# Transposing the attention probabilities with DMA instead of TensorE, in a fused AdaLN, sparse-attention and MoE kernel

### Which function is being tuned?

```python
h = layernorm(x) * (1 + ca) + sa                    # B, S, D = 4, 512, 512
# indexer: 16 heads of 128 decide which 64 keys a row may see
logits = relu(einsum('bthd,bsd->bhts', hadamard(h @ wq_idx), hadamard(h @ wk_idx)))
I = where(causal, einsum('bth,bhts->bts', h @ w_iw, logits), NEG)
vals, idx = top_k(I, 64)
# attention: 16 heads of 128, one shared key and value head
q, k, v = h @ wq, h @ wk, h @ wv
scores = where(valid, einsum('bthd,btkd->bhtk', q, k[idx]) * 128 ** -0.5, NEG)
p = softmax(scores)
o = einsum('bhtk,btkd->bthd', p, v[idx])
x = x + ga * (o.reshape(B, S, 2048) @ wo)
# then: x = x + gb * moe(layernorm(x) * (1 + cb) + sb), 16 routed experts and a shared one
```

### What does the change do?

In the phases beside an indexer (45 looped turns and three first ones, phases 1 to 3) the probabilities are scaled and split into f16 HI and LO in SBUF (`pw`, laid over `xr`), and each half is transposed into `pT` by one DMA of 128x1280 f16 (320 KB). PV then runs two heads behind the scores, per row tile, as 30 matmuls of 128 columns instead of 12 of 128 to 512. GpSimd scales 128x1 reciprocals instead of normalising. The turn's order changes, and so does the phase's end, where PV of the last head runs between parts of the output projection. Phase 4 keeps the old way. The core of the diff:

```diff
@@ -315,6 +329,18 @@
...
                 sp.dma_start(gaB[:], g_d[0, b:b + 1, :].to_broadcast([P, D])).then_inc(s["ga_in"], 16)
+                if b < B - 1:
+                    def transposes(h, b=b):
+                        g = H * b + h
+                        for part, ready in ((HI, "ph_hi"), (LO, "ph_lo")):
+                            sp.wait_ge(s[ready], 4 * g + 4)
+                            if part == HI:
+                                W(sp, s["pv_mm"], 4 * g)
+                            sp.sem_inc(s["spseen"])
+                            sp.dma_start(pT[:, part].rearrange("p (g n) -> p g n", n=P), pw[:, part],
+                                         transpose=True).then_inc(s["pt_in"], 16)
+                    heads(sp, transposes)
+                    sp.wait_ge(s["pt_in"], 32 * H * (b + 1))
                 for t in range(TT):
@@ -349,6 +375,13 @@
...
             for b in range(B):
+                def scaled(h, b=b):
+                    g = H * b + h
+                    for i, t in enumerate(ROWS):
+                        pool.wait_ge(s["rec_ok"], 4 * g + i + 1)
+                        pool.sem_inc(s["pseen"])
+                        pool.tensor_scalar(erecs[:, t:t + 1], erec[:, t:t + 1], SP_, 1.0, ALU.mult, ALU.mult).then_inc(s["recs_ok"], 1)
+
                 def norm(h, b=b):
@@ -356,7 +389,7 @@
...
                                            ALU.mult, ALU.mult).then_inc(s["pn_ok"], 1)
-                heads(pool, norm)
+                heads(pool, scaled if b < B - 1 else norm)
@@ -445,8 +478,19 @@
...
-                    act.wait_ge(s["pt_mm"], 4 * g + settled(i))
+                    act.wait_ge(s["pt_mm"], 4 * (g - H * (B - 1)) + settled(i))
                     act.activation(pT[:, HI, seen(KEYS[i])], TB[i], ACT.Copy, scale=SP_).then_inc(s["pt_hi"], 1)
+
+                def p_hi(h, bs=bs):
+                    g = H * bs + h
+                    if isinstance(h, int) and h == 0:
+                        for t in range(TT):
+                            W(act, x2_out[t], 16 * bs)
+                    W(act, s["pt_in"], 32 * g)
+                    for i, t in enumerate(ROWS):
+                        act.wait_ge(s["recs_ok"], 4 * g + i + 1)
+                        act.activation(pw[:, HI, span(t)], probs[:, span(t)], ACT.Identity,
+                                       scale=erecs[:, t:t + 1]).then_inc(s["ph_hi"], 1)
@@ -499,16 +543,17 @@
...
+                g = H * bs + H - 1
                 if do_idx:
-                    heads(act, body, between)
+                    two_first(act, body, between)
+                    p_hi(H - 1)
+                    o_hi(H - 2, g - 1)
+                    ln_affine(ph + 1)
                 else:
                     last_heads(act, last_body)
-                g = H * bs + H - 1
-                for i in range(TT):
-                    pt_hi(i, g)
+                    for i in range(TT):
+                        pt_hi(i, g)
                 o_hi(H - 1, g)
-                if do_idx:
-                    ln_affine(ph + 1)
                 if ph + 1 < B:
@@ -676,9 +721,17 @@
...
                     k = KEYS[i]
-                    dve.wait_ge(s["pt_hi"], 4 * g + settled(i))
+                    dve.wait_ge(s["pt_hi"], 4 * (g - H * (B - 1)) + settled(i))
                     dve.scalar_tensor_tensor(out=pT[:, LO, seen(k)], in0=TB[i], scalar=SP_, in1=pT[:, HI, seen(k)],
                                              op0=ALU.mult, op1=ALU.subtract).then_inc(s["pt_lo"], 1)
+
+                def p_lo(h, bs=bs):
+                    g = H * bs + h
+                    for i, t in enumerate(ROWS):
+                        dve.wait_ge(s["ph_hi"], 4 * g + i + 1)
+                        dve.scalar_tensor_tensor(out=pw[:, LO, span(t)], in0=probs[:, span(t)],
+                                                 scalar=erecs[:, t:t + 1], in1=pw[:, HI, span(t)],
+                                                 op0=ALU.mult, op1=ALU.subtract).then_inc(s["ph_lo"], 1)
@@ -705,7 +758,8 @@
...
                                 dve.wait_ge(s["g_st"], 32)
-                            W(dve, s["pt_mm"], 4 * gs)
+                            if bs == B - 1:
+                                W(dve, s["pt_mm"], 4 * (gs - H * bs))
                         dve.wait_ge(s["score_mm"], 4 * gs + settled(i))
@@ -716,20 +770,20 @@
...
-                def body(h, bi=bi, bs=bs, pt_lo=pt_lo, o_lo=o_lo, q_lo=q_lo, softmax=softmax):
+                def body(h, bi=bi, bs=bs, p_lo=p_lo, o_lo=o_lo, q_lo=q_lo, softmax=softmax):
                     gi, gs = H * bi + h, H * bs + h
-                    prev = not isinstance(h, int)
                     dve.wait_ge(s["qi_hi"], gi + 1)
...
                                              op0=ALU.mult, op1=ALU.subtract).then_inc(s["qi_lo"], 1)
-                    if prev:
-                        for i in range(TT):
-                            pt_lo(i, gs - 1)
+                    if not at(h, 0):
+                        p_lo(h - 1)
+                    if not at(h, 0, 1):
+                        o_lo(h - 2, gs - 2)
+                    acc(h, bi, 0, at(h, 0))
+                    acc(h, bi, 1, at(h, 0))
                     q_lo(h)
-                    for t in range(TT):
-                        acc(h, bi, t, isinstance(h, int))
-                    if prev:
-                        o_lo(h - 1, gs - 1)
+                    acc(h, bi, 2, at(h, 0))
+                    acc(h, bi, 3, at(h, 0))
                     softmax(h)
@@ -746,20 +800,23 @@
...
+                g = H * bs + H - 1
                 if do_idx:
-                    heads(dve, body, lambda ph=ph: ln_norm(ph + 1))
+                    two_first(dve, body, lambda ph=ph: ln_norm(ph + 1))
+                    p_lo(H - 1)
+                    o_lo(H - 2, g - 1)
+                    ln_lo(ph + 1)
                 else:
                     last_heads(dve, last_body)
-                g = H * bs + H - 1
-                for i in range(TT):
-                    pt_lo(i, g)
-                o_lo(H - 1, g)
-                if do_idx:
-                    ln_lo(ph + 1)
-                if ph + 1 >= B:
+                    for i in range(TT):
+                        pt_lo(i, g)
+                    o_lo(H - 1, g)
+                if ph + 1 >= B and not do_idx:
                     ln_norm(ph + 2)
                 if do_idx:
-                    topk(bi)
+                    topk(bi, lambda g=g, o_lo=o_lo: o_lo(H - 1, g), 5)
+                    if ph + 1 >= B:
+                        ln_norm(ph + 2)
                 if ph + 1 < B:
@@ -876,12 +933,26 @@
...
-                    pe.wait_ge(s["pt_lo"], 4 * g + i + 1)
+                    pe.wait_ge(s["pt_lo"], 4 * (g - H * (B - 1)) + i + 1)
                     k = KEYS[i]
...
                     ins.then_inc(s["pv_mm"], 1)
+
+                def pv_rows(g, bs=bs):
+
+                    pe.wait_ge(s["pt_in"], 32 * (g + 1))
+                    W(pe, s["o_lo"], g)
+                    for t in range(TT):
+                        n = 0
+                        for k in range(t + 1):
+                            for a, c in PASSES:
+                                o = OFF[t] + k * P
+                                ins = pe.matmul(OB[:, tok(t)], vv[:, bs % 2, a, k, :], pT[:, c, o:o + P],
+                                                start=(n == 0), stop=(n == 3 * t + 2))
+                                n += 1
+                    ins.then_inc(s["pv_mm"], 4)
@@ -904,27 +975,21 @@
...
                     gi, gs = H * bi + h, H * bs + h
-                    prev = not isinstance(h, int)
-                    if not prev:
+                    if at(h, 0):
                         if bi == 1:
...
-                    q_project(h, between=(lambda: turn(gs - 1)) if prev else None)
-                    if not prev:
+                    if not at(h, 0, 1):
+                        pv_rows(gs - 2)
+                    if at(h, 0):
                         pe.wait_ge(s["kv_lo"], 3 * bi + 3)
...
                     logit(gi, 1, qiT)
-                    if prev:
-                        pv(0, gs - 1)
-                        pv(1, gs - 1)
+                    q_project(h)
                     logit(gi, 2, qiT)
-                    if prev:
-                        pv(2, gs - 1)
                     logit(gi, 3, qiT)
-                    if prev:
-                        pv(3, gs - 1)
                     scores(h)
@@ -941,17 +1006,6 @@
...
-                if do_idx:
-                    heads(pe, body)
-                    ln_transpose(ph + 1, ph)
-                else:
-                    last_heads(pe, last_body)
-                g = H * bs + H - 1
-                turn(g)
-                for i in range(TT):
-                    pv(i, g)
-
-
                 def out_head(h, start, stop, tiles=range(TT)):
@@ -960,10 +1014,30 @@
...
-                pe.wait_ge(s["o_lo"], H * (bs + 1))
-                out_head(0, True, False)
```

(61 more changed lines are left out.)

### What does the profiler show before the change?

How to read it: one execution, slowest core, us unless ns; L and a number is a source line. 1 busy time by engine, 2 the same in 40 slices (tenths; PEclk the granted TensorE clock), 3 DMA queues, 4 the chain that set the end, 5 groups by cost and what they waited for, 6 DMA issues and landing times. The chain is left out here.

```text
span 2060.5 us, 41049 instructions
## 1 busy us (share of the span) xinstructions
PE 1882.0 (91%) x12896; PEld 1158.2 (56%) x12896; DVE 1410.2 (68%) x3016; ACT 977.9 (47%) x2015; POOL 525.9 (26%) x634
## 2 busy tenths in 40 slices
PE   8468699999999999998997799999999999999995
PEld 6223365545555455554554444488877878774442
DVE  4857776677767776777763644567777777777776
ACT  3143456506554256534652333356666665663331
POOL 1920112101111012101220372133333333334540
PEclk9789799999999999999998899999999999999998
DMA  9580000001000200001002384468887888856765
GB/s 342 210 325 0 0 0 0 0 8 60 0 0 0 67 0 0 0 21 46 0 0 72 134 306 158 178 242 290 284 292 273 286 282 286 289 211 234 262 197 174
DMA packets 92618, 284.77 MB, mean 138 GB/s; under 512 B 9608, under 2 KB 11144, under 8 KB 85392
## 3 DMA queue, kind: packets, MB, share of 16 engines
q1 hardware_dynamic: 68496, 143.51, 20.3%
q0 software_dynamic: 24064, 140.52, 19.2%
HBM read 216.87 MB, written 67.13 MB: 138 GB/s over the span
## 5 line engine op out<-in xcount | busy, mean ns | idle before, releaser
L1749 PE MATMUL fb<-tiles,wp 128*128 128x256 f16 (+3 forms) x3456 | 331.4, 255 | 11.8 <-DVE rhf L1552 10.8
L357 POOL TENSOR_SCALAR probs<-probs,erec 128x512 f32<-128x512 f32 (+3 forms) x256 | 132.0, 535 | 815.2 <-DVE erec L702 815.2
L1749 PEld LDWEIGHTS fb<-tiles,wp 128*128 128x128 f16 (+1 forms) x3456 | 298.6, 106 | 39.6 <-DVE rhf L1552 17.8
L1689 PE MATMUL fb<-wide,wp 128*128 128x512 f16 x1056 | 237.6, 382 | 4.8 <-DVE wp L1479 4.8
L1479 DVE SCALAR_TENSOR_TENSOR wp<-raw,wp 128x2816 f16<-128x2816 f32 (+1 forms) x92 | 203.1, 2208 | 50.6 <-ACT wp L1280 50.6
L779 PE MATMUL PJ<-hT,wide 128*128 128x512 f16 x768 | 177.2, 383 | 19.7 <-DVE iw L587 19.7
L466 ACT ACTIVATE probs<-probs,nmx 128x512 f32<-128x512 f32 (+3 forms) x256 | 140.5, 550 | 107.4 <-DVE nmx L712 107.4
L779 PE MATMUL PJ<-hT,wq 128*128 128x512 f16 x768 | 184.8, 381 | 1.8 <-ACT rl L391 1.8
L1689 PEld LDWEIGHTS fb<-wide,wp 128*128 128x128 f16 x1056 | 103.9, 99 | 131.5 <-DVE wp L1479 5.4
L1280 ACT ACTIVATE wp<-raw 128x2816 f16<-128x2816 f32 (+1 forms) x92 | 167.6, 1822 | 12.6 <-DMA raw<-in_w13s 12.6
L642 DVE SCALAR_TENSOR_TENSOR idx<-rl,iw,idx 128x128 f32<-128x128 f32 x240 | 134.3, 585 | 49.8 <-ACT rl L424 49.8
(11 more groups left out here) (241 smaller groups left out, 3074.4 us busy)
## 6 DMA issues: line engine op xcount, KB each, us to landing
raw<-in_w13s SPq DMA_DIRECT2D x44, 512.0 KB, 4.3
sorted_scratch<-zrow SPq DMA_DIRECT2D x20, 1024.0 KB, 13.2
tiles<-sorted_scratch SPq DMA_DIRECT2D x32, 512.0 KB, 4.5
expert_scratch<-yb SPq DMA_DIRECT2D x32, 512.0 KB, 4.3
raw<-in_w2s SPq DMA_DIRECT2D x44, 256.0 KB, 2.9
xt<-in_x SPq DMA_DIRECT2D x20, 256.0 KB, 4.3
wo<-in_wmod SPq DMA_DIRECT2D x4, 1024.0 KB, 10.6
oT<-in_wqi SPq DMA_DIRECT2D x4, 1024.0 KB, 7.8
```

What stands on the lines that cost most here:

```text
L357: pool.tensor_scalar(probs[:, span(t)], probs[:, span(t)], erec[:, t:t + 1], 1.0, ALU.mult, ALU.mult).then_inc(s["pn_ok"], 1)
L1689: ins = pe.matmul(bank[slot][:], wp13[:, wslot_, a, a0:a0 + P], hT[:, c, k, blk(b)], start=(i == 0), stop=(i == 11))
L1749: ins = pe.matmul(HB[ct][0:m, g, 0:w], wp13[:, u, a, a0:a0 + m], xT[:, u, c * KT + k, 0:w], start=(n == 0), stop=(n == 11))
```

### What were the times without the change?

| | before |
|---|---|
| median of 3 runs | 2062.01 us |
| span of the profiled execution (its own time is not listed apart from the three runs) | 2060.5 us |
| TensorE busy, whole span | 1882.0 us (91%) |
| VectorE / ScalarE / GpSimd busy, whole span | 1410.2 / 977.9 / 525.9 us |
| GpSimd normalising `probs` (L357) | 132.0 us, 256 instructions |
| head turns of phase 2 (475 to 640 us): TensorE busy | 162.09 of 165.00 us |
| the same stretch: VectorE / ScalarE / GpSimd busy | 117.32 / 99.34 / 28.87 us |
| the same stretch: mean busy share of the DMA engines | 0.00 |
| one turn (510.65 to 521.81 us): TensorE / VectorE / ScalarE busy | 11.16 / 7.90 / 6.71 of 11.16 us |
| the same turn: q split, ScalarE then VectorE (L461, L692); logits 2 and 3 on TensorE | 0.61, 0.68; about 1.0 us |
| the end of phase 1's heads (401.38 to 409.00 us): TensorE busy, granted clock | 4.52 of 7.62 us, 0.78 |

### Did it help?

The kernel now needs 1.0% more time.

The changed kernel took 2088.52 us (median of 4 runs, 2081.41 to 2090.71), the kernel before 2062.49 us beside it. The ratio is 1.0102, 95% interval 1.0068 to 1.0135: slower by about 1%.

What follows compares the result with a forecast made beforehand. TensorE was taken to bound the turns beside an indexer: 45 turns falling from 11.16 to about 10.4 us give 34 us, phase ends 9 us, together 43 us, so 2019 us. Range: 8 times in 10 between 1990 and 2110 us.

Steps and rivals of the forecast that it cites:

- What bounds the turn: Looped turn beside an indexer: TensorE busy for all 11.16 us; without the ten transposes (1.09 us) its floor falls to about 10.1.
- Narrow PV matmuls keep their rate: PV in the turn: 30 matmuls of 128 columns, the same 3840 columns, some 0.04 us each, stay near 1.6 us.
- The scores wait for q: In the turn only logits 2 and 3 cover q's split, so scores wait about 0.4 us; turn about 10.4 us.
- The transfers, named as the new risk: Single-buffered `pw` and `pT`: 3.3 us a transfer, 6.6 for two, loop about 8.7 us, under the turn.
- The ends of the phases: Last head's normalising (2.40 us idle) and split now lie under the output projection: about 3 us in three phases, 9 us.
- The strongest case against the forecast: Transposing transfers of 5.5 us lengthen each turn by 1.7 us: about 2140 us; break-even near 4.6; any slower outcome got 0.26.

### Why was the prediction wrong?

The main cause of the measured outcome: the change made each looped turn 0.59 us shorter, 23.1 us in 39 turns, but its new instruction order at the borders of the phases left TensorE standing, and that cost 47.6 us. (A phase runs one head of the next input's indexer and one of this input's attention side by side in each of 16 turns; its borders are its first two turns and its end, with the output projection and the top-k.) With only that order altered in three places, and all transposing DMAs kept, the kernel took 2028.6 us, against 2088.5 for the change as made and about 2063 for the kernel before.

- **What bounds the turn: right.** TensorE was named, busy for all of the 11.16 us. With the ten transposes gone the turn takes 10.57 us, and TensorE is busy for 10.29 of them.
- **Narrow PV matmuls keep their rate: right.** 30 matmuls of 128 columns were put at 1.6 us; they held TensorE for 1.67 us, 56 ns each. The Trainium skill, page "TensorE: Matmul & The Clock Gate", section "Wait — 56ns, not 53.3ns?", has 55.6 ns for N = 128 at the upper clock; the trace agrees.
- **The scores wait for q: right, a little short.** About 0.4 us was put on it. From the start of logits 2 and 3 to the start of the scores it is 1.58 us, of which about 1.1 us is their work, so near 0.5 us. The turn was put at 10.4 us, though the forecast's own terms, 10.1 and 0.4, add up to 10.5; it is 10.57. At 0.76 us each, 45 turns were to give 34 us; at 0.59 us the 39 turns from head 2 to head 15 gave 23.1. Head 1, counted among the 45, became slower, and head 15's turn lies in the border.
- **The transfers, named as the new risk: right, and not the cause.** 3.3 us each was estimated, one behind the other, 6.6 us for the pair; 3.5 us is the median, and the pair overlaps: in the turn at 525 us the two instructions stand in the queue from 527.59 to 530.51 us, and the DMA engines are busy for about 3.5 us in all. No PV matmul of a turn waits for them. The Trainium skill, page "Advanced Engine Details and Errata", section "X-Bar Transpose (TRN2)", says that transposing DMAs are as fast as regular ones. The trace agrees as far as its rows go: 3.5 us for 320 KB stands between plain loads of expert weights of 256 KB (2.8 us) and 512 KB (4.3 us).
- **The ends of the phases: the step that failed.** "That now lies under the output projection, about 3 us in each of three phases, 9 us" followed the last head's transposes and PV only. Its output has to be split as well, and the diff puts VectorE's half ahead of round 5 of the top-k's rounds 0 to 7. A round takes 3.7 us, and ScalarE's half was ready before round 3. TensorE stood 10.0 to 10.3 us at the end of each phase, where the kernel before had stood 2.40, 0.50 and 1.42 us at the end of phase 1. With the split ahead of round 3 as the only alteration it stood 2.6 us and the kernel took 2068.7 us. Even with all three places altered the ends of phases 1 and 2 are only 2.8 us better than before, together, and not 3 us each.
- **The starts of the phases: left out.** The move of q's projection behind the logits was judged in the loop, where PV covers the split of the indexer's query. Heads 0 and 1 have no PV, and old VectorE work (a residual addition, a layer norm) stands ahead of that split. In phase 2 the gaps grew from 1.03 and 2.91 to 3.62 and 6.27 us; the three starts took 19.2 us more. With q's projection put back first in those two heads as the only alteration the kernel took 2065.5 us.
- **The layer norm behind the top-k in phase 3: left out.** The diff shows the move. TensorE waited 10.7 us for it. With the norm moved to the midway point, beside the split, as the only alteration the kernel took 2078.3 us, and that wait was gone.
- **The clock: left out.** Behind the longer gaps the granted clock is at its lower level for some us: twelve projection matmuls that take 2.75 us in the loop took 5.07 and 4.57 us in heads 0 and 1 of phase 2.

The strongest case against the forecast, a transposing transfer of 5.5 us, was the wrong one. It looked for trouble in the new operation, and the trouble was in old operations that were moved to make room for it. That 2088.5 us lies inside the stated range of 1990 to 2110 us is luck: the one case given for a slower kernel was slow transfers, and they were not slow.

With the three places altered the kernel is 35.0 us faster than the kernel before, of the 43 us forecast; that is what the transposing DMAs and the shorter turn are worth here.

Open: 4.5 us of the difference arise before head 0 of phase 1, where the diff changes no compute instruction. The traces of the four kernels with altered order have 1.1 to 4.0 us there, all with the same instructions up to that point, so part of it at least varies from run to run.

### What carries over to other kernels?

A change to a loop's body is priced in the loop, but its order also runs in the first and last turns, where the work that covers a wait is missing: walk through those turns, engine by engine, and price each moved instruction by what now stands ahead of it on its own engine. When a busy engine's gap is closed, look for the next wait behind it before counting the gain; in phase 3 a gap closed by 7.4 us only made the next one 8.7 us longer. Count a gap of TensorE with the slow matmuls behind it.

### What did the runs show of the hardware?

- A transposing DMA of 128x1280 f16 from SBUF to SBUF lands 3.5 us after issue (3.3 to 4.8, 96 of them), and its instruction holds the issuing queue for 1.25 to 2.16 us. Two a head make 62 GB/s of traffic in the loop, and the instructions compared were not slower for it: the projection's twelve matmuls take 2.75 us in both kernels, and ScalarE's exponentials 550 ns on average in both.
- They are made of small packets. The page of the kernel before has 9608 packets under 512 B, that of the kernel after 135560: about 1312 more for each of the 96 transfers.
- TensorE's granted clock fell to its lower level, 1.2 GHz, while the engine stood: in the gap from 420.7 to 430.7 us it was 1.00 up to 425.0 us and 0.50 from 426.0 us on. Behind the gap it stayed at 0.50 for another 5 us of work. The 24 matmuls of the output projection there took 7.8 us; behind a gap of 2.6 us, in the kernel with the earlier split, the same 24 took 6.5 us.
